# Two unread products of 384 columns ahead of the sums of every tile in the relation layer's node stage

**Trace summary.** The page is one execution under the profiler, slowest core; times in us unless marked ns, Lnnn a source line. Parts: engine busy times, 40 slices in busy tenths (PEclk is TensorE's granted clock), DMA queues, the critical chain, the costliest instruction groups (busy, mean ns, idle before and its releaser), DMA issues. The chain is left out here.

```text
span 3279.4 us, 47591 instructions
## 1 busy us (share of the span) xinstructions
PE 2154.2 (66%) x10935; PEld 1873.2 (57%) x10935; DVE 1683.5 (51%) x5452; ACT 945.0 (29%) x3043; POOL 2044.5 (62%) x1817
## 2 busy tenths in 40 slices
PE   5458888876859999995646666776535555555530
PEld 3357777765748888885435556666434444444430
DVE  3367777775123333334526666667664444444426
ACT  2356666652124444442200000000012222222210
POOL 3577776730017777772157777770548888888883
PEclk9655555555559999997765555555666666666655
DMA  5655544420513333331044444440035555555545
GB/s 212 234 147 146 144 137 135 138 78 17 193 49 91 89 90 90 90 92 37 37 130 133 131 133 137 135 134 12 12 81 80 80 78 79 79 79 79 79 52 180
DMA packets 322945, 340.02 MB, mean 104 GB/s; under 512 B 118323, under 2 KB 240880, under 8 KB 321466
## 3 DMA queue, kind: packets, MB, share of 16 engines
q0 software_dynamic: 113152, 163.68, 24.3%
q1 hardware_dynamic: 209626, 174.53, 17.8%
HBM read 264.10 MB, written 75.48 MB: 104 GB/s over the span
## 5 line engine op out<-in xcount | busy, mean ns | idle before, releaser
L2352 POOL DMA_INDIRECT side<-e_merged,e_row x416 | 649.4, 1561 | 142.7 <-issue 107.3
L655 POOL DMA_INDIRECT e_gathered<-rel_src_table,rel_idx x416 | 436.3, 1049 | 203.3 <-issue 121.2
L1696 POOL DMA_INDIRECT e_kv<-kv_table,e_idx x416 | 421.4, 1013 | 126.0 <-issue 124.9
L434 POOL DMA_INDIRECT e_gathered<-msg_src_table,e_idx x416 | 399.6, 961 | 125.7 <-issue 116.2
L1223 ACT COPY e_spread<-e_ps_t 32x128 f32<-32x128 f32 x832 | 212.0, 255 | 375.4 <-PE e_ps_t L2262 350.2
L2262 PE MATMUL e_ps_t<-ident,e_onehot 128*128 128x128 f32 x104 | 46.7, 451 | 389.9 <-DVE e_onehot L1215 389.9
L1743 PE MATMUL e_ps_q<-e_window,e_spread 64*128 64x128 f32 x832 | 214.6, 437 | 111.5 <-DMA e_window<-q_table 72.2
L712 PE MATMUL e_ps_a<-e_typed,e_rel 128*128 128x72 f32 x832 | 206.0, 429 | 98.9 <-DVE e_typed L836 98.9
L698 PE MATMUL e_ps_r<-e_window,e_spread 64*128 64x128 f32 x832 | 215.3, 437 | 67.0 <-DMA e_window<-rel_dst_table 37.9
L1743 PEld LDWEIGHTS e_ps_q<-e_window,e_spread 64*128 64x128 f32 x832 | 185.0, 325 | 127.2 <-DMA e_window<-q_table 93.8
L2262 PEld LDWEIGHTS e_ps_t<-ident,e_onehot 128*128 128x128 f32 x104 | 18.3, 176 | 416.9 <-DVE e_onehot L1215 416.9
(11 more groups left out here) (419 smaller groups left out, 4658.3 us busy)
## 6 DMA issues: line engine op xcount, KB each, us to landing
e_src_all<-src_padded SPq DMA_DIRECT2D x104, 256.0 KB
e_keys<-tile_keys SPq DMA_DIRECT2D x104, 128.0 KB
e_window<-rel_dst_table SPq DMA_DIRECT2D x416, 32.0 KB
e_offsets<-group_offsets SPq DMA_DIRECT2D x104, 128.0 KB
e_attr<-in_edge_attr_dram SPq DMA_DIRECT2D x103, 128.0 KB
rel_src_table<-t_up SPq DMA_DIRECT2D x5, 2560.0 KB
n_parts<-side SPq DMA_DIRECT2D x40, 320.0 KB
side<-n_zeros SPq DMA_DIRECT2D x48, 256.0 KB
```

The source lines that it names most:

```text
L434: pool.indirect_dma_start(to[:, u, j, :], None, table, bass.IndirectOffsetOnAxis(ap=numbers[:, half, u * J + j:u * J + j + 1], axis=0)).th ...
L655: pool.indirect_dma_start(gathered[:, q % GS, j, :], None, rel_table, bass.IndirectOffsetOnAxis(ap=rel_idx[:, q * J + j:q * J + j + 1], ax ...
L1696: pool.indirect_dma_start(kv[:, slot, j, :], None, kv_table, bass.IndirectOffsetOnAxis(ap=idx[:, half, k * J + j:k * J + j + 1], axis=0)). ...
L2352: pool.indirect_dma_start(side[copy], bass.IndirectOffsetOnAxis(ap=row[:, s4, j:j + 1], axis=0), merged[:, s4, j, :], None, compute_op=ALU ...
```

**Starting point.**

- time, median of 3 runs: 3276.14 us (3275.95 to 3276.39)
- profiled execution, own time: 3281.18 us
- its span: 3279.4 us
- mean granted TensorE clock over the span: 0.645
- PE busy: 2154.2 us (66%)
- PEld (weight loads) busy: 1873.2 us (57%)
- DVE busy: 1683.5 us (51%)
- ACT busy: 945.0 us (29%)
- POOL busy: 2044.5 us (62%)

**Task.**

```python
for r in range(R):                       # R = 4 edge types
    ...
    V = rel_t @ W_V[r] + b_V[r]
    ...
    attn = ex / jnp.maximum(denom[tgt], 1e-16)
    h = h + jax.ops.segment_sum(V * attn[:, None], tgt, num_segments=num_nodes)
return jax.nn.elu(h)
...
x = _layernorm(x + _L0_gnn_ref(x, ...), axis=-1)
```

**Patch.** A helper `keep_warm` issues a number of float32 products of the identity with the first columns of `iota`, into PSUM that nobody reads. `rel_nodes` calls it ahead of each tile's sums with 2 products, into slots 5 to 7 (384 columns) of the same `ps_h` tensor. There are 25 tiles, so 50 products are added. Nothing waits for them on a semaphore of their own.

```diff
+    def keep_warm(pe, spare, times):
+
+        for _ in range(times):
+            pe.matmul(spare, ident[:, :], iota[:, 0:spare.shape[-1]], start=True, stop=True, skip_group_check=True)
...
                         if g >= 2:
                             pe.wait_ge(elu, g - 1)
                         for k in range(KN):
+                            keep_warm(pe, ps_h[s][:, KN:8, :].rearrange("p k f -> p (k f)"), 2)
                             for r in range(R):
                                 pe.matmul(ps_h[s][:, k, :], of_nodes(agg, g, k, R, r), wv[:, r, :], start=(r == 0), stop=False, skip_group_check=True)
```

**Outcome.** The edit cost 0.78% of the run time.

| | before | with the change |
|---|---|---|
| time, median | 3276.05 us (3275.91 to 3276.39, 4 runs) | 3301.57 us (3300.59 to 3302.52, 4 runs) |
| ratio | | 1.0078, 95% interval 1.0062 to 1.0094 |
| the stage: first product for `ps_h` to the last for `ps_t` | 819.13 to 960.69, 141.56 us | 818.85 to 985.86, 167.01 us |
| mean granted clock over the span | 0.645 | 0.658 |
| span of the profiled execution | 3279.4 us | 3300.7 us |

The kernel became 25.5 us slower, and the stage of the change alone grew by 25.45 us. (The two spans differ by 21.3 us only: the profiled execution of before took 3281.18 us, 5.1 us above the median.

A forecast was written before the change was run, and what follows sets the result against it. TensorE was taken to bound the stage as a serial chain. Products of 35 us less 8 us returned gave +27 us at the upper level throughout, +70 us at the lower; likeliest +34 us, 3310 us, range 3298 to 3342 us.

The forecast's parts named there:

- Where the cost lands: In the sums of all 25 tiles: TensorE bounds a serial chain, so whatever is added lengthens it and nothing hides it.
- The cost of the products: Ahead of the tiles' sums: 50 products of 384 columns add 35 us at the upper clock level, 70 us at the lower.
- The return in the sums: In the 25 tiles' sums: a higher clock wins 5 to 6 us, since strided weight loads set the `wv` products' pace.
- The return beyond the sums: In the tables and the start of the message layer: a higher clock wins an estimated 2 us more.
- Whether the clock holds: Across the stage: dense products should raise the clock, sums between may let it fall for some time; likeliest sum +34 us.
- The other side: In sums and tables: raised clock halves the sums' whole time, saving about 42 and 8 us, about 3261 us; faster 0.04.

**Why the prediction was right.**

The change made the kernel 25.5 us slower, 3276.05 to 3301.57 us. The main cause is 50 added products on a stage where TensorE is the bound: they took 33.7 us, and the higher clock that they brought gave back only 8.3 us, because the stage's own products, once the clock is up, are paced by strided weight loads that don't get faster with it: a tile's sums fell from 3.38 to 3.03 us only, where with adjacent weights they take 1.73 us at the upper level.

**Where the cost lands: right.** The prediction held the stage for a serial chain through TensorE, in which nothing hides an added product. The stage grew by 25.45 us, the whole of the difference in time, and TensorE's waits for the norm were as long as before (5.99 us behind the third group's sums in both kernels).

**The cost of the products: right, 1.3 us too high.** The prediction took the difference between 512-column products at the two clock levels, 2.04 and 1.10 us, as half of the lower level's streaming, and got 35 us for 50 products of 384 columns at the upper level. They took 1.29 us a pair at the upper level and 2.72 us for the first pair, 33.7 us together. With one product a tile instead of two, a product took 0.64 us and the kernel 3285.55 us, so the cost goes with the count.

**The return in the sums: right, and its reason was tested.** The prediction expected 5 to 6 us from the clock, since the four products with `wv` took 2.12 us at the lower level and 2.05 us where it was partly up. The own sums of a tile fell from 3.38 to 3.03 us and those of the stage by 7.9 us, somewhat more than the 5 to 6 us: the 3.16 us that it counted on came from a tile in which the clock was not fully up. The trace of the kernel before also had a tile wholly at the upper level, behind the first tables, of 3.02 us. It named strided weight loads as the pace. With the same weights read from adjacent elements a tile took 3.15 us at the lower level and 1.73 us at the upper, a gain of 1.42 us from the clock where strided weights gain 0.35 us. The loads tell the same: 190 ns at the upper clock if adjacent, 330 ns at either clock if strided by 80 bytes. The reason holds for the upper level only: at the lower one adjacent weights take just 0.23 us off a tile.

By the Trainium skill, page "SBUF — State Buffer", section "Door 1: The DMA port swizzle", consecutive accesses get full bandwidth within a 16-byte line of SBUF, and each access that goes to a new line pays a penalty. The strides here are 80 and 20 bytes. At the upper clock the runs agree: a load took 330 ns strided and 190 ns adjacent, and adjacent weights took 26.3 us off the kernel without extra products, 3276.32 to 3249.99 us. At the lower clock the loads' durations show no penalty: 335 ns strided in the kernel before, and 333 ns adjacent for the identity of the 8-column products (medians).

**The return beyond the sums: mis-sized.** The prediction put 2 us on the tables and on the message layer's start. The tables and turns gained 0.4 us: after each wait of 4.7 to 6 us for the norm, five turns took 1.33 us in both kernels, the time of the lower level (0.77 us at the upper). The message layer's start gained nothing: behind 17 us in which TensorE was idle, its first 512-column product took 2.05 us, as before, and the next one began 1 us later behind it than before. The return came out near the forecast, 8.3 against 8 us, by luck in part: the sums gave 2.4 us more than the middle of 5 to 6 us, the rest 1.6 us less than the 2 us.

**Whether the clock holds: the step that put the forecast too high.** The prediction feared that the sums between the dense products let the clock fall for part of the time, and for that went to +34 us from the +27 us that it had worked out for the upper level throughout. Measured: the clock rose behind the first pair of extra products, within the first tile, and stood at 1.00 from 836 to 860 us; within a group's sums it never fell. What it feared is what happens when the ten products of a group are put in front of its tiles: the first three tiles took 3.03, 3.15, 3.43 us, and the kernel took 3311.78 us. Of the 8.4 us by which the forecast was high, 7 us are this allowance; the sum of +27 us for the upper level throughout was 1.5 us off, most of it the 1.3 us on the cost of the products.

**The other side.** The way to a faster kernel was that the clock would halve the sums' whole time, which gave 3261 us. With strided weights it doesn't. With adjacent ones it nearly does (3.15 to 1.73 us), and even there the extra products about break even where the clock was down (31.9 us without and 32.5 us with them for the first ten tiles) and cost 6 to 7 us a group where it was up anyway. With adjacent weights, too, the kernel was 20 us slower with the extra products than without, 3269.94 against 3249.99 us.

**What lifts the clock.** Extra products of 8 columns instead of 384 left the granted clock at 0.50 over 24 us in which TensorE was busy all the time, and that kernel took 3295.65 us, 19 us more than before for the instructions alone. With 384 columns the same stretch, just as busy, had a granted clock of 1.00. The kernel without extra products had 0.50 in 30 us without a gap. So being occupied is not enough to lift the clock here. By the Trainium skill, page "TensorE: Matmul & The Clock Gate", section "Part 1: The HAM clock gate", the throttled state is the default and activity of the array releases it. The runs agree in part: the clock came up with the 384-column products between the tiles, and stayed at 0.50 with the 8-column ones, though TensorE was busy for 24.00 of 24.00 us with either.

**What to carry to other kernels.**

Before buying a higher TensorE clock with unread products, compare the weight loads of the stage at both levels. Where loads set the pace, the clock has little to give back, and laying the weights out in adjacent elements is worth more (26 us here, most of it in groups where the clock was up; measured with the elements in another order; the producers of `agg` would have to write that layout, and what that costs was not measured). Unread products have a chance only where the clock is down and the stage's own time would nearly halve, and even there they about broke even at best here; where the stream holds the clock by itself they are plain cost. If they are used, few, placed between the tiles, lose the least: one a tile lost 8 us, two lost 25 us, the same ones bunched in front 35 us. Fewer than one a tile was not tried.

**What the runs showed of the hardware that was not expected.**

- TensorE was busy for 24.00 of 24.00 us at a granted clock of 0.50 with extra products of 8 columns, and for 24.00 of 24.00 us at 1.00 with 384 columns: a full busy row says nothing of the clock level.
- A float32 weight load from adjacent elements took 337 ns at the lower and 189 ns at the upper level. One with a stride of 80 bytes took 335 ns in the median of the kernel before, mostly at the lower level, and 332 ns with the change, mostly at the upper.
- A product of 8 columns costs 0.36 us at the lower clock (0.71 us for two), more than half of the 0.64 us that one of 384 columns costs at the upper.
- The same stream of products stayed at the lower clock for 30 us when it began there, and held the upper one for 9 us when it began there (adjacent weights, first two groups against the later three). Why the level at the start matters was not tried.
